# A transformer block on one core: first transfer moved to ScalarE's queue, five hand-written instruction orders changed

## Chip, core and metric

The kernel runs on one NeuronCore of one Trainium2 chip. Its time is the device time of one execution in microseconds (us). The five engines (TensorE, VectorE, ScalarE, GpSimd, SyncE) have instruction queues of their own, each in order, and meet through semaphores. In the profile they are PE, DVE, ACT, POOL and SP; PEld is TensorE's loading of weights, SPq and ACTq are the issues of transfers by SyncE and ScalarE.

## What is computed

The input x has 16 images of 256 tokens with 256 features, float32. Cut to what matters:

```python
mod = silu(c) @ wmod                     # per image: sa, ca, ga, sb, cb, gb
h = layernorm(x) * (1 + ca) + sa
q, k, v = h @ Wq, h @ Wk, h @ Wv         # 16 heads of 16; rotary on q and k
attn = lightning_attention(q, k, v)      # decayed causal products, a state carried over chunks
x = x + ga * (rms_norm(attn) @ Wo)
h = layernorm(x) * (1 + cb) + sb
x = x + gb * (h @ weight.T + top-2 of 8 low-rank experts (rank 16), chosen by softmax(h @ router))
```

ga and gb are first kept away from zero: at least 0.25 in size, with their sign.

## The kernel before

Everything is float32. The large products are done in three passes: an operand is split into a high part (rounded to the type that TensorE multiplies in one pass) and a low part, and high x high, high x low and low x high are added (`mm3`). One image b is the unit. Its way is: stats1, mean1 (VectorE), moments1 (ScalarE), spreads1 (the power -0.5, GpSimd), norm1 (ScalarE), t1 (transposition on TensorE), h_full and h_high (ScalarE), h_low (GpSimd: the low part, hTlo), then on TensorE project(b, 0), project(b, 1) (queries and keys of a half of the tokens each) and values(b). rot and rotate (VectorE, GpSimd) and plain_dims (ScalarE) do the rotary step, t2 transposes again, qk_evac copies out. scores(b) are the products of queries and keys, mask(b, 0) and mask(b, 1) (VectorE) multiply them by the decay, kv and take_state make the chunk states, inter(b) is the part through the states, and pv(b, 0), pv(b, 1) multiply the masked products of a half with the values. These values lie in a spread form, vx, which four transfers issued by SyncE (spread_values) write. Then square, a_high (ScalarE), a_low (VectorE), square_sum (GpSimd), sum_squares, out_proj (TensorE), gate_attention, add_attention. The experts' stage follows: stats2 to norm2, t4, h2_full, h2_high, h2_low, f1 (router and first low-rank product), the choice of two on VectorE, weigh, t5, z_high, z_low, base, lora_b, gate_experts, add_experts, store.

A round i holds scores(i) of one image, project(i + 2, ·) of a later one, out_proj(i - 2), and the experts of image i - 7 and i - 8. Each queue's order is written by hand: a prologue (rounds 0 and 1), a loop `for i in range(2, 13)`, and a list for what is left after it. Between queues nothing but semaphores sets an order. PSUM's eight banks are shared by a fixed rotation (`BANKS`, `take`): scores(b) may begin when a_low(b - 1) has freed bank 6, and inter(b) when both masks of b are done. The first products of TensorE (first_modulations, line 387) need csilu, ident and the first part of wmod. The weights' high and low parts are made once, by split_high and split_low on VectorE, at `i == 3` for wbase (two instructions of 128x512) and at `i == 4` for wb (128x256), at the end of those rounds; base(0) in round 8 is the first to read them. Bytes of the first transfers: X[b] 256 KB each, each part of wmod 512, wqkv 768, ident 64, cT 16.

Of the kernel before, what the change touches and what calls it, by code (L numbers as in the profile page):

```python
# [23 lines left out]
P = 128  # L24
NB = 16
NT = 2
E = 256
# [55 lines left out]
def build(nc, a):  # L83
    ctx = ExitStack()
    with ctx:
# [136 lines left out]
        def _(sp):  # L222
# [69 lines left out]

            spread_values(0)
            load(8)
            store_gates()
# [4 lines left out]
            for i in range(2, 13):  # L300
                spread_values(i)
                load(i + 8)
                attention_gate(i - 1)
                experts_gate(i - 7)
                store(i - 10)

            store(3)
            attention_gate(12)
            spread_values(13)
# [3 lines left out]
            experts_gate(6)  # L313
            store(5)
            spread_values(15)
            experts_gate(7)
            experts_gate(8)
            store(6)
            attention_gate(14)
            store(7)  # L320
            experts_gate(9)
            experts_gate(10)
            store(8)
            store(9)
            attention_gate(15)
            experts_gate(11)
            experts_gate(12)
            store(10)
            experts_gate(13)
            store(11)  # L330
# [11 lines left out]
        def _(pe):  # L342
# [283 lines left out]
            scores(0)  # L626
# [5 lines left out]
            project(2, 0)  # L632
            project(2, 1)
            t1(3)
# [8 lines left out]
            project(3, 0)  # L643
            t1(4)
            project(3, 1)

            for i in range(2, 13):
# [12 lines left out]
                pv(i, 1)  # L660
                project(i + 2, 0)
# [17 lines left out]
            project(15, 0)  # L679
            base(5)  # L680
            project(15, 1)
            lora_b(5)
            scores(14)
            values(15)
            t4(7)
            out_proj(12)
            t5(6)
            t2(15)
            f1(7)
            kv(15)  # L690
            inter(14)
# [1175 lines left out]
```

## Time and profile before

| | us |
|---|---|
| median of 3 runs | 263.89 (263.78 to 263.92) |
| the profiled execution | 263.3 |
| its span, first to last instruction | 261.5 |
| TensorE busy in it | 244.3 (93%) |
| VectorE, ScalarE, GpSimd busy | 202.4, 196.1, 178.8 |
| TensorE's granted clock, mean | 1.000 |

The span is 1.8 us shorter than the profiled execution's time. A busy share is a mean over the whole span; TensorE's products are pipelined, and the end of one is modelled.

### The profile page before, as it was taken

Reading aid. Unit: us, or ns where it says so; the run is one execution under the profiler, and the core shown is the slowest. Engines: PE = TensorE matmul, PEld = TensorE weight load, DVE = VectorE, ACT = ScalarE, POOL = GpSimd, SP = SyncE. Lnnn points to the kernel's source line nnn. Section 1 sums busy time; section 2 is a strip of 40 time slices with the busy share of each in tenths; the row PEclk is TensorE's granted clock in tenths of the full one; section 3 lists DMA queues with packets and bytes.
Section 4 is the critical chain, followed back from the end, with each engine's and each line's share of the span. In section 5 each row is a group of like instructions: output and inputs, shape, how many; then the busy total and the mean of one; then the engine's idle time right before and its main releaser. Section 6 shows DMA issues by size and latency. Waiting matters only on the chain.

```text
span 261.5 us, 11466 instructions
## 1 busy us (share of the span) xinstructions
PE 244.3 (93%) x4392; PEld 218.9 (84%) x4392; DVE 202.4 (77%) x679; ACT 196.1 (75%) x482; POOL 178.8 (68%) x235
## 2 busy tenths in 40 slices
PE   0999798999798999999999999899999999999984
PEld 0778687889697888989898998789899999999973
DVE  2598686778797887989697896848597889798873
ACT  2559888788777889999789797868758785685740
POOL 4279445859476686969396776838476776997863
PEclk9999999999999999999999999999999999999999
DMA  6993303032221403112011040401321110324232
GB/s 188 392 336 80 108 8 90 26 93 48 62 73 33 100 18 112 45 45 60 6 44 40 20 107 3 122 7 60 104 73 55 58 47 18 119 74 140 63 117 85
DMA packets 25381, 21.43 MB, mean 82 GB/s; under 512 B 2528, under 2 KB 24160, under 8 KB 25328
## 3 DMA queue, kind: packets, MB, share of 16 engines
q1 hardware_dynamic: 25040, 20.51, 26.5%
q8 instruction: 35, 0.57, 0.9%
q10 hardware_dynamic: 288, 0.19, 0.2%
q14 instruction: 18, 0.15, 0.2%
HBM read 12.28 MB, written 4.23 MB: 63 GB/s over the span
## 4 chain that ended last, share of the span: by engine, by line
PE 80%; POOL 6%; issue 6%; DVE 4%; DMA 2%; ACT 1%; SPq 0%; DVEq 0%; POOLq 0%; ACTq 0%
PE ps L344 52%; PE ps L347 18%; PE ps L446 5%; PE ps L404 2%; PE ps L559 2%; DMA wmod<-in_wmod 2%; POOL h2Tlo L1148 2%; POOL rstd L1096 1%; POOL X L1177 1%; POOL X L1170 1%; PE ps L525 1%; POOL hTlo L1139 1%; DVE aTlo L1421 1%; DVE pT L1410 0%; DVE rotc L1362 0%
## 5 line engine op out<-in xcount | busy, mean ns | idle before, releaser
L1114 POOL TENSOR_TENSOR qk<-rotc,rots 128x256 f32<-128x256 f32 x32 | 23.7, 741 | 42.9 <-DVE rots L1365 42.9
L344 PE MATMUL ps<-wqkv_hi,hThi 128*128 128x512 f32 (+1 forms) x128 | 47.1, 368 | 0.2 <-POOL hTlo L1139 0.2
L344 PE MATMUL ps<-wqkv_lo,hThi 128*128 128x512 f32 (+1 forms) x128 | 43.2, 338 | 0.0
L344 PE MATMUL ps<-wqkv_hi,hTlo 128*128 128x512 f32 (+1 forms) x128 | 43.2, 338 | 0.0
L1410 DVE TENSOR_TENSOR pT<-ps,dmask 128x1024 f32<-128x1024 f32 x32 | 37.7, 1219 | 6.4 <-PE ps L344 6.4
L1096 POOL TENSOR_TENSOR rstd<-ve,half 128x2 f32<-128x2 f32 x32 | 23.1, 723 | 9.0 <-ACT neg L766 9.0
L344 PEld LDWEIGHTS ps<-wqkv_hi,hThi 128*128 128x128 f32 x128 | 24.1, 188 | 5.4 <-issue 2.4
L1362 DVE TENSOR_TENSOR rotc<-ps,small 128x256 f32<-128x256 f32 x32 | 13.5, 421 | 17.5 <-PE ps L344 17.4
L344 PEld LDWEIGHTS ps<-wqkv_hi,hTlo 128*128 128x128 f32 x128 | 24.1, 188 | 2.9
L1170 POOL TENSOR_TENSOR X<-X,up 128x512 f32<-128x512 f32 x16 | 20.6, 1286 | 7.1 <-DVE up L1443 7.1
L344 PEld LDWEIGHTS ps<-wqkv_lo,hThi 128*128 128x128 f32 x128 | 24.1, 188 | 1.6
L1177 POOL TENSOR_TENSOR X<-X,up 128x512 f32<-128x512 f32 x15 | 19.3, 1287 | 8.7 <-DVE up L1549 8.7
L845 ACT ACTIVATE qk<-ps 128x256 f32<-128x256 f32 x32 | 12.2, 382 | 14.9 <-DVE rots L1365 14.7
L1127 POOL TENSOR_TENSOR kd<-qk,small 64x256 f32<-64x256 f32 (+1 forms) x32 | 20.7, 650 | 2.6 <-ACT qk L845 0.4
L1139 POOL TENSOR_TENSOR hTlo<-hT,hThi 128x512 fp32r<-128x512 f32 x16 | 21.1, 1321 | 1.6 <-ACT hThi L817 1.6
L344 PEld LDWEIGHTS ps<-q_m,kT 32*64 32x64 f32 x1024 | 15.6, 130 | 7.2 <-issue 6.9
L344 PE MATMUL ps<-q_m,kT 32*64 32x128 f32 x1024 | 19.4, 278 | 2.3 <-DVE aTlo L1421 2.3
L1148 POOL TENSOR_TENSOR h2Tlo<-wmod,h2Thi 128x512 fp32r<-128x512 f32 x16 | 20.7, 1293 | 1.1 <-ACT h2Thi L836 1.1
L347 PE MATMUL ps<-pT,vx 128*32 128x64 f32 x1024 | 20.3, 230 | 1.1 <-issue 1.1
L881 ACT ACTIVATE q_m<-ps,small 128x512 f32<-128x512 f32 x32 | 20.2, 687 | 0.0
L347 PEld LDWEIGHTS ps<-pT,vx 128*32 128x32 f32 x1024 | 18.3, 151 | 1.5 <-issue 1.3
L347 PE MATMUL ps<-wbase_hi,h2Thi 128*128 128x256 f32 x64 | 19.1, 299 | 0.3 <-DVE up L1549 0.2
(115 smaller groups left out, 780.6 us busy)
## 6 DMA issues: line engine op xcount, KB each, us to landing
X<-in_x SPq DMA_DIRECT2D x16, 256.0 KB, 4.5
vx<-v SPq DMA_DIRECT2D x64, 64.0 KB, 2.1
out<-X SPq DMA_DIRECT2D x15, 256.0 KB, 2.3
gate_a<-gates_dram SPq DMA_DIRECT2D x16, 128.0 KB, 3.6
gate_b<-gates_dram SPq DMA_DIRECT2D x16, 128.0 KB, 3.0
wmod<-in_wmod SPq DMA_DIRECT2D x3, 512.0 KB, 6.1
wqkv<-in_wqkv SPq DMA_DIRECT2D x1, 768.0 KB, 7.5
dmask<-in_dmask SPq DMA_DIRECT2D x1, 512.0 KB, 9.1
```

Source lines behind the costliest of these rows:

```text
L344: return pe.matmul(out, lhsT, rhs, start=start, stop=stop)
L347: return pe.matmul(out, lhsT, rhs, start=start, stop=stop, skip_group_check=True)
L881: last = act.activation(q_m[b % 2][:, :, :, :, x, :].rearrange("p t n f q -> p t (n f) q"), q[:, :, 1].rearrange("p t (m q) -> p t m q", q ...
L1096: pool.tensor_tensor(rstd[p][:], ve[p][:], half[:], ALU.pow).then_inc(S[f"rstd{x}_done"], 1)
L1114: pool.tensor_tensor(qk[t][b % 2][:, :, :, 0:8].rearrange("p w h d -> p (w h) d"), rotc[t][:], rots[t][:], ALU.add).then_inc(S[f"rotadd{t} ...
L1127: pool.tensor_tensor(kd[b % 2][rows, t], qk[t][b % 2][rows, 1], kdecay[rows].unsqueeze(2).broadcast_to([rows.stop, H, D]), ALU.mult).then_ ...
L1139: pool.tensor_tensor(hT_s[b % 2][1][:], hT[b % 2][:], hT_s[b % 2][0][:].bitcast(F32), ALU.subtract).then_inc(S["hT_split"], 1)
L1148: pool.tensor_tensor(h2T_s[b % 2][1][:], h2T[b % 2], h2T_s[b % 2][0][:].bitcast(F32), ALU.subtract).then_inc(S["h2T_split"], 1)
L1170: pool.tensor_tensor(X[:, b], X[:, b], up[b % 2][:], ALU.add).then_inc(S["x1_done"], 1)
L1177: pool.tensor_tensor(X[:, b], X[:, b], up2[b % 2][:], ALU.add).then_inc(S["out_done"], 1)
L1362: dve.tensor_tensor(rotc[t][:], x[:, :, 0:8], rcos[:, t].unsqueeze(1).broadcast_to([P, 2 * H, 8]), ALU.mult)
L1410: dve.tensor_tensor(pT[t][:].rearrange("p f r n x q -> p (f r) (n x q)"), scores_ps[:, :, t * NH * 2 * C:(t + 1) * NH * 2 * C], dmask[:], ...
```

## The change

- wmod's first part becomes the first transfer of ScalarE's queue, ahead of ident, and leaves SyncE's. wqkv is issued before X[1].
- store_gates() comes before spread_values(0) on SyncE.
- The prologues of all five queues have another order. On TensorE t1(1) comes after project(0, 1), and t1(2) after scores(0).
- wbase's split_high and split_low move from the end of round 3 into round 2, those of wb from the end of round 4 into rounds 5 and 6.
- In rounds 10 and 11 project(i + 2, 0) stands between pv(i, 0) and pv(i, 1).
- The loops end at 11, and round 12 with all that follows is written out in another order on every queue.

No computation is added or left out.

```diff
@@ -231,10 +231,9 @@
 
             wmod_dram = a["wmod"].rearrange("(k p) n -> p k n", p=P)
             load(0)
-            sp.dma_start(wmod[:, :, 0:2 * E], wmod_dram[:, :, 0:2 * E]).then_inc(S["wmod1_loaded"], 16)
             sp.dma_start(wmod[:, :, 2 * E:4 * E], wmod_dram[:, :, 2 * E:4 * E]).then_inc(S["wmodg_loaded"], 16)
+            sp.dma_start(wqkv[:], a["wqkv"].rearrange("(k p) n -> p k n", p=P)).then_inc(S["wqkv_loaded"], 16)
             load(1)
-            sp.dma_start(wqkv[:], a["wqkv"].rearrange("(k p) n -> p k n", p=P)).then_inc(S["wqkv_loaded"], 16)
             load(2)
             load(3)
             sp.dma_start(wmod[:, :, 4 * E:], wmod_dram[:, :, 4 * E:]).then_inc(S["wmod2_loaded"], 16)
@@ -290,44 +289,48 @@
                 sp.dma_start(gates_dram, gates16).then_inc(S["gates_stored"], 16)
                 sp.wait_ge(S["gates_stored"], 16)
 
+            store_gates()
             spread_values(0)
             load(8)
-            store_gates()
             spread_values(1)
             load(9)
             attention_gate(0)
 
-            for i in range(2, 13):
+            for i in range(2, 12):
                 spread_values(i)
                 load(i + 8)
                 attention_gate(i - 1)
                 experts_gate(i - 7)
                 store(i - 10)
 
...
@@ -611,27 +614,27 @@
             first_modulations()
             t1(0)
             gates()
-            t1(1)
             project(0, 0)
             project(0, 1)
+            t1(1)
+            second_shifts()
             values(0)
-            second_shifts()
+            second_scales()
+            t2(0)
             project(1, 0)
-            t2(0)
-            second_scales()
             values(1)
             kv(0)
             project(1, 1)
+            scores(0)
             t1(2)
-            scores(0)
             t2(1)
             inter(0)
             kv(1)
             pv(0, 0)
             pv(0, 1)
             project(2, 0)
+            t1(3)
             project(2, 1)
-            t1(3)
             scores(1)
             values(2)
             t2(2)
@@ -641,10 +644,10 @@
             pv(1, 0)
             pv(1, 1)
             project(3, 0)
+            project(3, 1)
             t1(4)
-            project(3, 1)
-
-            for i in range(2, 13):
+
+            for i in range(2, 12):
                 scores(i)
                 values(i + 1)
                 t4(i - 7)
@@ -657,19 +660,41 @@
                 kv(i + 1)
                 sum_squares(i - 1)
                 pv(i, 0)
-                pv(i, 1)
-                project(i + 2, 0)
+
+                if i in (10, 11):
+                    project(i + 2, 0)
+                    pv(i, 1)
+                else:
+                    pv(i, 1)
+                    project(i + 2, 0)
                 t1(i + 3)
                 base(i - 8)
                 project(i + 2, 1)
 
+            lora_b(3)
+            scores(12)
+            t4(5)
+            values(13)
+            out_proj(10)
+            f1(5)
+            t5(4)
+            sum_squares(11)
+            t2(13)
+            project(14, 0)
+            inter(12)
+            kv(13)
+            pv(12, 0)
+            pv(12, 1)
+            project(14, 1)
+            base(4)
+            t1(15)
             lora_b(4)
+            t4(6)
             scores(13)
             values(14)
-            t4(6)
             out_proj(11)
+            t5(5)
             f1(6)
-            t5(5)
             t2(14)
...
             lora_b(7)
-            t4(10)
+            out_proj(14)
+            f1(10)
             t5(8)
-            f1(9)
+            sum_squares(15)
+            t4(11)
             base(8)
-            pv(15, 0)
-            pv(15, 1)
             lora_b(8)
-            f1(10)
-            sum_squares(15)
+            f1(11)
             t5(9)
-            t4(11)
+            t4(12)
             base(9)
+            t5(10)
             lora_b(9)
-            t5(10)
-            f1(11)
-            t4(12)
+            out_proj(15)
+            f1(12)
+            t4(13)
             base(10)
+            t5(11)
             lora_b(10)
-            t4(13)
-            f1(12)
-            t5(11)
-            out_proj(15)
+            f1(13)
             base(11)
-            f1(13)
+            t5(12)
             lora_b(11)
-            t5(12)
             t4(14)
             base(12)
+            t5(13)
             lora_b(12)
             f1(14)
-            t5(13)
+            t4(15)
             base(13)
-            t4(15)
             lora_b(13)
+            t5(14)
             f1(15)
-            t5(14)
             base(14)
             lora_b(14)
             t5(15)
...
 
         @block.scalar
         def _(act):
+            act.dma_start(wmod[:, :, 0:2 * E], a["wmod"].rearrange("(k p) n -> p k n", p=P)[:, :, 0:2 * E]).then_inc(
+                S["wmod1_loaded"], 16)
             act.dma_start(ident[:], a["ident"]).then_inc(S["ident_loaded"], 16)
             act.wait_ge(S["c_loaded"], 16)
             act.activation(ctmp[:, 0], cT[:], ACT.Exp, scale=-1.0).then_inc(S["c_exp"], 1)
...
@@ -1177,31 +1220,31 @@
                 pool.tensor_tensor(X[:, b], X[:, b], up2[b % 2][:], ALU.add).then_inc(S["out_done"], 1)
 
             spreads1(0)
+            h_low(0)
             spreads1(1)
-            h_low(0)
             spreads1(2)
+            rotate(0, 0)
+            spreads1(3)
+            decayed_keys(0, 0)
+            rotate(0, 1)
             h_low(1)
-            rotate(0, 0)
-            rotate(0, 1)
+            scale_wo()
             decayed_keys(0, 1)
-            decayed_keys(0, 0)
-            spreads1(3)
+            spreads1(4)
             rotate(1, 0)
-            scale_wo()
             decayed_keys(1, 0)
-            spreads1(4)
             rotate(1, 1)
             decayed_keys(1, 1)
             h_low(2)
+            spreads1(5)
             rotate(2, 0)
             decayed_keys(2, 0)
+            square_sum(0)
             rotate(2, 1)
             h_low(3)
-            square_sum(0)
             decayed_keys(2, 1)
-            spreads1(5)
-
...
-            add_attention(12)
-            root_mean_square(13)
+            square_sum(14)
+            add_experts(6)
             add_attention(13)
-            spreads2(11)
-            add_experts(6)
-            square_sum(14)
+            h2_low(8)
+            h2_low(9)
+            root_mean_square(14)
+            square_sum(15)
+            add_experts(7)
             spreads2(12)
-            h2_low(8)
-            root_mean_square(14)
-            add_experts(7)
-            h2_low(9)
+            add_attention(14)
             h2_low(10)
-            square_sum(15)
             add_experts(8)
-            add_attention(14)
             spreads2(13)
             root_mean_square(15)
+            h2_low(11)
             add_experts(9)
-            h2_low(11)
+            add_attention(15)
+            spreads2(14)
+            add_experts(10)
             h2_low(12)
-            add_experts(10)
-            spreads2(14)
...
+            silu()
             stats1(0)
             mean1(0)
-            silu()
+            take_modulations(0)
+            split_high(1, wqkv[:, :, qk_columns], [w[:, :, qk_columns] for w in wqkv_s], "wqkv_loaded", 16)
             stats1(1)
-            take_modulations(0)
+            stats1(2)
             mean1(1)
-            split_high(1, wqkv[:, :, qk_columns], [w[:, :, qk_columns] for w in wqkv_s], "wqkv_loaded", 16)
-            stats1(2)
             split_low(1, wqkv[:, :, qk_columns], [w[:, :, qk_columns] for w in wqkv_s])
             split_high(2, wqkv[:, :, v_columns], [w[:, :, v_columns] for w in wqkv_s], "wqkv_loaded", 16)
-            split_low(2, wqkv[:, :, v_columns], [w[:, :, v_columns] for w in wqkv_s])
             mean1(2)
             stats1(3)
             rot(0, 0)
+            split_low(2, wqkv[:, :, v_columns], [w[:, :, v_columns] for w in wqkv_s])
             mean1(3)
             stats1(4)
             rot(0, 1)
             mean1(4)
             take_gates()
-            rot(1, 0)
             stats1(5)
             mean1(5)
+            rot(1, 0)
             decayed_queries(0)
             take_modulations(1)
             take_state(0)
             rot(1, 1)
             mask(0, 0)
             mask(0, 1)
+            split_high(3, wo[:], [w[:] for w in wo_s], "wo_scaled", 1)
+            stats1(6)
+            split_low(3, wo[:], [w[:] for w in wo_s])
             take_state(1)
             decayed_queries(1)
-            stats1(6)
             rot(2, 0)
             a_low(0)
-            split_high(3, wo[:], [w[:] for w in wo_s], "wo_scaled", 1)
+            rot(2, 1)
             mean1(6)
-            rot(2, 1)
             mask(1, 0)
             mask(1, 1)
-            split_low(3, wo[:], [w[:] for w in wo_s])
             mean_square(0)
+            decayed_queries(2)
             take_state(2)
-            decayed_queries(2)
             rot(3, 0)
 
-            for i in range(2, 13):
+            for i in range(2, 12):
                 a_low(i - 1)
+                if i == 2:
+                    split_high(4, wbase[:], [w[:] for w in wbase_s], "w2_loaded", 16 * 4)
                 rot(i + 1, 1)
                 mask(i, 0)
                 mask(i, 1)
                 gate_experts(i - 9)
                 stats2(i - 3)
+                if i == 2:
+                    split_low(4, wbase[:], [w[:] for w in wbase_s])
                 gate_attention(i - 2)
                 z_low(i - 8)
                 largest_logit(i - 7)
+                if i == 5:
+                    split_high(5, wb[:], [w[:] for w in wb_s], "w2_loaded", 16 * 4)
                 stats1(i + 5)
                 logit_differences(i - 7)
                 logits_less_max(i - 7)
                 experts_ahead(i - 7)
                 expert_ranks(i - 7)
                 first_two(i - 7)
+                if i == 6:
+                    split_low(5, wb[:], [w[:] for w in wb_s])
                 mean2(i - 3)
                 mean_square(i - 1)
                 sum_of_two(i - 7)
@@ -1619,121 +1681,138 @@
                 expert_weights(i - 7)
                 weigh(i - 7)
                 rot(i + 2, 0)
-                if i == 3:
-                    split_high(4, wbase[:], [w[:] for w in wbase_s], "w2_loaded", 16 * 4)
-                    split_low(4, wbase[:], [w[:] for w in wbase_s])
-                if i == 4:
-                    split_high(5, wb[:], [w[:] for w in wb_s], "w2_loaded", 16 * 4)
-                    split_low(5, wb[:], [w[:] for w in wb_s])
-
...
```

The rest of the diff is of the same kind: the same calls in another order on SyncE, ScalarE, GpSimd and VectorE, above all after the loop.

## Rows read from the trace of the kernel before

**Rows 1.** The page: busy time of an engine; fetches of instructions, packets and MB.
```profile
PE 244.3 (93%) x4392; PEld 218.9 (84%) x4392; DVE 202.4 (77%) x679; ACT 196.1 (75%) x482; POOL 178.8 (68%) x235
...
q8 instruction: 35, 0.57, 0.9%
```

**Rows 2.** Timeline, all engines, 0 to 16 us: start us, duration, engine, line, operation.
```profile
0.72 0.44 ACTq L752 DMA_DIRECT2D ident<-in_ident  x1
...
1.75 0.46 SPq L234 DMA_DIRECT2D wmod<-in_wmod  x1
...
5.66 0.19 DVE L1283 TENSOR_TENSOR csilu<-cT,ctmp 128x32 f32<-128x32 f32 x1
...
6.42 3.57 PE L344 MATMUL ps<-csilu,wmod 128*128 128x16 f32 x16 [6.42 <-DMA wmod<-in_wmod]
...
10.80 0.69 DVE L1307 CAST wqkv_hi<-wqkv 128x1024 fp32r<-128x1024 f32 x1 [0.33 <-DMA wqkv<-in_wqkv]
...
11.55 0.75 DVE L1320 BATCH_NORM_STATS2 stat<-X 128x6 f32<-128x256 f32 x2
...
12.22 1.21 DVE L1311 TENSOR_TENSOR wqkv_lo<-wqkv,wqkv_hi 128x1024 fp32r<-128x1024 f32 x1
...
14.62 0.50 PE L344 MATMUL ps<-wqkv_hi,hThi 128*128 128x512 f32 x1 [0.15 <-POOL hTlo L1139]
```

**Rows 3.** TensorE's timeline, rounds 0 to 5 (in brackets the idle time before).
```profile
30.88 0.58 PE L347 MATMUL ps<-qdT,state 64*64 64x64 f32 x24 [0.94 <-DVE pT L1410]
...
36.46 1.35 PE L344 MATMUL ps<-q_m,kT 32*64 32x128 f32 x64
...
40.73 0.31 PE L344 MATMUL ps<-ones,wmod 128*32 128x1 f32 x16 [0.44 <-POOL wmod L1155]
...
47.09 1.21 PE L344 MATMUL ps<-q_m,kT 32*64 32x128 f32 x64
...
57.85 1.21 PE L344 MATMUL ps<-q_m,kT 32*64 32x128 f32 x64
...
70.03 1.20 PE L344 MATMUL ps<-q_m,kT 32*64 32x128 f32 x64 [1.36 <-DVE aTlo L1421]
...
81.83 1.20 PE L344 MATMUL ps<-q_m,kT 32*64 32x128 f32 x64 [0.98 <-DVE aTlo L1421]
```

**Rows 4.** TensorE's timeline, rounds 10 to 12 and the tail.
```profile
143.76 1.21 PE L344 MATMUL ps<-q_m,kT 32*64 32x128 f32 x64
...
158.28 1.21 PE L344 MATMUL ps<-q_m,kT 32*64 32x128 f32 x64
...
168.99 0.48 PE L347 MATMUL ps<-pT,vx 128*32 128x64 f32 x13 [1.13 <-issue]
...
174.25 1.21 PE L344 MATMUL ps<-q_m,kT 32*64 32x128 f32 x64
...
250.16 0.39 PE L347 MATMUL ps<-wb_hi,zThi 128*128 128x256 f32 x1 [0.48 <-DVE zTlo L1537]
```

**Rows 5.** Windows: engines' busy time, then clock, DMA share, GB/s.
```profile
4.00:5.00 1.00, 0.00 (x0) 0.00 (x0) 0.83 (x3) 0.00 (x0) 0.00 (x0) 1.00 1.04 334
```

**Rows 6.** The chain that ended last, round 11: start us, us, what.
```profile
171.51 1.42 PE ps L347 x12
```

**Rows 7.** SyncE's timeline of issues, 19 to 50 us.
```profile
24.50 0.50 SPq L290 DMA_DIRECT2D gates_dram<-up  x1
26.99 2.54 SPq L285 DMA_DIRECT2D vx<-v  x4
```

**Rows 8.** VectorE's timeline at the end of round 3.
```profile
68.06 1.11 DVE L1311 TENSOR_TENSOR wbase_lo<-wbase,wbase_hi 128x512 fp32r<-128x512 f32 x1
69.10 0.68 DVE L1421 TENSOR_TENSOR aTlo<-ps,aThi 128x512 fp32r<-128x512 f32 x1
```

**Rows 9.** Transfers that began between 166.6 and 167.6 us, by queue.
```profile
q8 instruction: 1, 0.02, 6.0%
```

**Rows 10.** Windows: PE, PEld, DVE, ACT, POOL busy in the tail.
```profile
220.00:240.00 20.00, 19.88 (x269) 19.28 (x268) 17.22 (x73) 13.50 (x36) 18.38 (x20) 1.00 0.31 97
```

More of the change, by code:

```diff
@@ L305, in _ @@
                 store(i - 10)
+            store(2)
+            experts_gate(5)
             store(3)
+            spread_values(12)
+            attention_gate(11)
+            spread_values(13)
             attention_gate(12)
-            spread_values(13)
             store(4)
@@ L679, in _ @@
             project(15, 0)
+            project(15, 1)
+            out_proj(12)
             base(5)
-            project(15, 1)
+            scores(14)
+            t4(7)
+            values(15)
             lora_b(5)
[L683 to L686, printed above, removed]
+            f1(7)
             t5(6)
             t2(15)
-            f1(7)
+            inter(14)
             kv(15)
-            inter(14)
             sum_squares(13)
@@ L958, in _ @@
             qk_evac(1)
+            norm1(4)
             a_high(0)
@@ L1216, in _ @@
                 h2_low(i - 7)
+            root_mean_square(10)
+            add_experts(2)
+            square_sum(11)
+            spreads2(7)
             add_experts(3)
+            rotate(13, 1)
+            rotate(13, 0)
+            decayed_keys(13, 0)
+            h_low(14)
+            decayed_keys(13, 1)
+            add_attention(10)
+            spreads2(8)
+            root_mean_square(11)
+            rotate(14, 1)
+            add_experts(4)
             rotate(14, 0)
+            h2_low(5)
+            decayed_keys(14, 1)
             square_sum(12)
-            add_experts(4)
-            rotate(14, 1)
-            decayed_keys(14, 1)
-            root_mean_square(11)
             decayed_keys(14, 0)
@@ L1621, in _ @@
                 rot(i + 2, 0)
-                if i == 3:
-                    split_high(4, wbase[:], [w[:] for w in wbase_s], "w2_loaded", 16 * 4)
-                    split_low(4, wbase[:], [w[:] for w in wbase_s])
-                if i == 4:
-                    split_high(5, wb[:], [w[:] for w in wb_s], "w2_loaded", 16 * 4)
-                    split_low(5, wb[:], [w[:] for w in wb_s])
-            a_low(12)
+            a_low(11)
+            rot(13, 1)
+            gate_experts(3)
+            mask(12, 0)
@@ new lines, in _ @@
+            mask(12, 1)
+            gate_attention(10)
+            largest_logit(5)
+            mean_square(11)
+            z_low(4)
+            logits_less_max(5)
+            logit_differences(5)
+            experts_ahead(5)
+            expert_ranks(5)
+            rot(14, 0)
+            first_two(5)
+            sum_of_two(5)
+            decayed_queries(13)
+            take_state(13)
+            a_low(12)
+            one_over_sum(5)
+            expert_weights(5)
+            rot(14, 1)
@@ L1630, in _ @@
+            stats2(9)
+            weigh(5)
             gate_experts(4)
-            rot(14, 1)
+            stats2(10)
             mask(13, 0)
             mask(13, 1)
-            stats2(10)
-            mean2(10)
             gate_attention(11)
+            z_low(5)
             largest_logit(6)
+            logits_less_max(6)
             logit_differences(6)
-            z_low(5)
+            mean2(9)
+            stats2(11)
             experts_ahead(6)
             mean_square(12)
+            mean2(10)
```

239 lines of the change are left out of this document (128 added, 111 removed).

## Prediction

> **What bounds the kernel now.** I read the page first. TensorE is busy 244.3 of 261.5 us, 93%, and no other engine comes near it [rows 1]. The change takes away no product and adds none, so its worth lies in TensorE's 17.2 us of idle time alone. Where is it? I went through TensorE's timeline for holes. It begins at 6.42, waiting for the transfer of the modulations' weights [rows 2], and after its last product the last gate, add and store still have to run. What an order can reach lies between, in few places: 0.94 before round 0's inter-chunk products, 0.44 before round 1's sums of squares, 1.36 before scores(4), 0.98 before scores(5) [rows 3], 1.13 in round 11 and 0.48 near the end [rows 4]. Between them are rounds with no hole: from scores(2) to scores(3) are 57.85 - 47.09 = 10.76 us [rows 3], the price of a round while the experts' stage has not begun. I use it as the yardstick: what a neighbour takes beyond it is stall.
>
> **The start.** One transfer moves: wmod's first part leaves SyncE's queue, where its issue stood at 1.75, and takes the place of ident on ScalarE's, at 0.72 [rows 2]. That is 1.03 us earlier, the upper bound. It can't all come through. The engines of the transfers are full from 4 us on (share 1.04, 334 GB/s [rows 5]), and wmod now runs beside SyncE's queue, where before it had it nearly to itself. With even sharing, up to 256 KB of the gates' weights (which used to stand behind it) pass before its last byte: 256 KB at 334 GB/s is 0.75 us. ident, for which TensorE also waits, now stands behind it on the same queue: 64 KB, 0.2 us. So the lower bound is 1.03 - 0.95, about 0.1. I take 0.6, the middle. csilu is no obstacle: it was ready at 5.85 [rows 2] and silu() now comes first on VectorE. The first product starts near 5.8.
>
> Does that reach the projections? From the first product to project(0, 0) are 14.62 - 6.42 = 8.2 us, and the last wait in them was for GpSimd's hTlo [rows 2]. 5.8 + 8.2 = 14.0. The other arm is VectorE's: wqkv comes ahead of X1 and behind nothing of wmod's first part in its queue, so 256 KB less stand ahead of it, 0.75 us by the same rate, and its cast starts at 10.05 instead of 10.80. After the cast (0.75 to the next start) the new order has stats1(1), stats1(2) (0.75 each) and mean1(1) (I take 0.25) before split_low(1), 1.21 [rows 2]: 10.05 + 0.75 + 1.5 + 0.25 + 1.2 = 13.75. The later is 14.0: **0.6 us**, bounds 0.1 to 1.0.
>
> A rule of the Trainium skill speaks against this part: "DMA: Bandwidth & Descriptors", section "Rules for kernel authors", says that spreading transfers over the issuing engines doesn't help their rate, since all run on the same 16 engines and interleave, and saves issue time only. The trace's full share agrees so far [rows 5]. By that rule alone the gain would be my lower bound.
>
> **Rounds 0 and 1.** X1's landing is now behind 768 KB of wqkv, 2 us later, so all of image 1 comes later up to project(1, ·). The order makes room: t1(1) moves behind project(0, 1), and second_shifts, values(0), second_scales and t2(0) come before project(1, 0). Walking the five queues with such durations I get hTlo(1) at about 21.3 and TensorE's need of it at 21.5, so it just fits; if image 1 is 1 us late, up to 0.8 us of stall stand there. What is won: from scores(0) the way to inter(0) is fixed by the two masks on VectorE, which held TensorE 0.94 before 30.88 [rows 3]; t1(2), some 0.45, now fills part of that hole instead of lying ahead of scores(0). Round 1 took 47.09 - 36.46 = 10.63 [rows 3]. It has no out_proj, and 12 products of 256 columns take 1.42 [rows 6], so 10.76 - 1.42 = 9.34 would do: 1.3 of stall, of which the 0.44 before the sums of squares is named. square_sum(0) now comes before rotate(2, 1) on GpSimd, and take_state and the split of Wo change places on VectorE. I take 0.45 + half of 1.3, less 0.2: **0.9 us**, bounds -0.6 (the holes stay, and image 1 is late) and +1.6.
>
> On SyncE store_gates(), with its wait for gates_done, moves ahead of spread_values(0). Before, the store was issued at 24.50 and four issues of vx took 2.54 [rows 7]. With the gates ready at about 22.3 (my walk) and the same way from the store's issue to the first of those issues, 26.99 - 24.50 = 2.5, the landing is waited for until 24.9 and the four issues put vx(0) near 29.5. pv(0, 0) came a us after 30.88, so I cost this at nothing; if take_gates comes 2 us late, that cover is gone and 0.5 us shows.
>
> **The splits.** At the end of round 3 wbase's low part, 1.11 us, stands right before a_low(3) at 69.10, and scores(4) waits for that a_low at 70.03 [rows 3, 8]: from 57.85 on, 12.18 us against 10.76, 1.42 lost. wb's split does it in round 4: 81.83 - 70.03 = 11.80, 1.04 lost. The change puts each half alone into the middle of rounds 2, 5 and 6. Which work hides it there? VectorE next owes the masks; in round 2 rot(3, 1) and the masks come some 0.6 later, while values, out_proj and t2, more than twice 1.42 us of products [rows 6], still stand between scores and pv. An a_low is no longer behind a split. **2.4 us**, bounds 1.4 (a half still leans on a mask or a_low) and 2.46.
>
> **Rounds 10 and 11.** Here the halves of pv are parted by project(i + 2, 0). From 143.76 to 158.28 are 14.52, and from 158.28 to 174.25 are 15.97: round 11 alone lost 1.45, in the hole inside pv before 168.99 [rows 4]. Nothing of the data ended it. Both halves' masks were made long before, and the products stopped after the 51st. But one block of TensorE's instructions was being fetched in just that stretch [rows 9]: there are 35 such blocks of 16 KB for 8784 products and weight loads [rows 1], one for each 250 or so. Just before the hole stand t2, inter, kv, sum_squares and 51 products of pv, 8 + 24 + 24 + 16 + 51 = 123 products or about 250 instructions with their loads, in some 3 us: its quickest stretch. My reading is that the fetch, begun as the block before was entered, came 1.3 us after it was needed. The six products of project(13, 0) in the middle, 512 columns each and so as long as 12 of 256, are only 12 instructions but 1.42 us [rows 6]: they stretch the same block by what was missing. The block's edge depends only on the count of instructions, which the change leaves alone up to there. **1.3 us**, bounds 0 and 1.45. In round 10 no hole existed, so the same edit is worth nothing; pv's second half ends 1.4 us later and a_low(10) keeps t1, base and the second projection as cover, over 2.8 us by [rows 6].
>
> The skill's "Runtime: NRT & Kernel Launch", "Instruction fetch mechanics", says that blocks of 256 instructions are fetched while the one before runs, and calls the cost of crossing mostly hidden. By it this hole would have another cause and stay.
>
> **The tail.** From round 12 on all five queues are re-ordered. TensorE is busy 19.88 of 20 us from 220 to 240, GpSimd 18.38 [rows 10], and the one hole of size is the 0.48 before lora_b(13) [rows 4]. t5(13) now comes before lora_b(12), which should close it; a GpSimd so full can as well give back more. **0.2 us**, bounds +0.6 and -1.5.
>
> **Sum.** 0.6 + 0.9 + 2.4 + 1.3 + 0.2 = 5.4 us. The profiled execution took 263.3 us for its 261.5 of span, 0.6 under the median of the runs; 263.3 - 5.4 = 257.9, and from the median 263.89 the forecast is **258.5 us**.
>
> **Rivals.** (1) The fetch isn't the cause of round 11's hole, or it hits another place, since the order after round 12 makes new quick stretches (kv(15), pv(14), scores(15)): the 1.3 goes, 259.8. For it: one hole in 35 blocks is a rare thing. Against: no datum ends it. Chance 0.14. (2) The start gives nothing and the holes of rounds 0 and 1 only move, because wmod shares the full engines and image 1 is late: 1.5 less, 260.0. This is the case of the skill's rule above. Chance 0.15. (3) The tail hands back 1.5 to 3 us through GpSimd's queue, where adds that wait for TensorE stand ahead of the next image's root: about 261. Chance 0.09. (4) The other sign: the same mechanism at every one of images 12 to 15. spreads2(b) stands behind an add_experts that waits for a lora_b, and t4(b) waits for spreads2(b). Each such turn must cost 1.35 us more than now to eat 5.4, from there on it decides; at 1.6 each the time is 264.9. Against it: GpSimd has 1.6 us left in 20 and TensorE has base and lora_b products to fill with. Chance 0.05. (5) The splits lean on another wait: 1 of the 2.4 is lost, 259.5. Chance 0.07. The rest, 0.50, is the forecast.
>
> **Range and chances.** All good ends together: 1.0 + 1.6 + 2.46 + 1.45 + 0.6 = 7.1, 256.8. Rivals 1, 2 and 5 fall within 260.0, two of them at once give 261.3. I give 256.6 to 261.4. A measurement of this kernel tells some 0.2% from no change. Faster by more: 0.92; within: 0.03; slower: 0.05, rival 4.
>
> **What would show it.** First product of TensorE at 5.3 to 6.3, project(0, 0) near 14.0; scores(2) 1 to 2 us before 47.09; both rounds after scores(3) at 10.76; no hole inside pv(11); from scores(12) to the end of the span no more than the 261.5 - 174.25 = 87.25 us of before [rows 4]. The prediction is wrong if TensorE waits anew in rounds 2 to 9, or if GpSimd's adds hold t4 in the tail.

## The result, and the profile after

| | before | after |
|---|---|---|
| median of 18 runs each, us | 263.69 (262.63 to 264.33) | 261.44 (260.72 to 263.08) |
| profiled execution, its span | 263.3, 261.5 | 261.58, 259.8 |

The ratio is 0.9924, 95% interval [0.9911, 0.9937]: faster by 0.76%, 2.0 us off 263.69, or 2.2 by the medians. The forecast was 258.5, range 256.6 to 261.4; the time lies just above the range, and less than half of the 5.4 us came.

The page says little of it: TensorE's busy time rose by 2.2 us with the same products. My reading is that short holes and slower stretches count as busy: the eight products of gates() alone went from 2.91 to 3.60 us, below.

```profile
PE 246.5 (95%) x4392; PEld 218.8 (84%) x4392; DVE 202.7 (78%) x679; ACT 195.2 (75%) x482; POOL 178.9 (69%) x235
```

The reading that works is TensorE's timeline, from scores(i) to scores(i + 1). These are the starts of scores(0), (1), (2), (3), (4), (5), then (10), (11), (12) and (15), with the holes and waits that matter between them; they answer to [rows 3, 4]:

```profile
27.25 1.21 PE L347 MATMUL ps<-q_m,kT 32*64 32x128 f32 x64
...
30.97 0.58 PE L350 MATMUL ps<-qdT,state 64*64 64x64 f32 x24 [0.67 <-DVE pT L1464]
...
36.56 1.22 PE L347 MATMUL ps<-q_m,kT 32*64 32x128 f32 x64
...
41.25 0.58 PE L350 MATMUL ps<-qdT,state 64*64 64x64 f32 x24 [0.72 <-ACT vk L893]
...
46.88 1.20 PE L347 MATMUL ps<-q_m,kT 32*64 32x128 f32 x64
...
53.05 0.69 PE L347 MATMUL ps<-vk,kd 64*64 64x64 f32 x24 [0.56 <-issue]
...
58.42 1.21 PE L347 MATMUL ps<-q_m,kT 32*64 32x128 f32 x64
...
69.21 1.21 PE L347 MATMUL ps<-q_m,kT 32*64 32x128 f32 x64
...
79.96 1.21 PE L347 MATMUL ps<-q_m,kT 32*64 32x128 f32 x64
...
141.97 1.21 PE L347 MATMUL ps<-q_m,kT 32*64 32x128 f32 x64
...
156.80 1.21 PE L347 MATMUL ps<-q_m,kT 32*64 32x128 f32 x64
...
172.33 1.21 PE L347 MATMUL ps<-q_m,kT 32*64 32x128 f32 x64
...
212.40 1.69 PE L347 MATMUL ps<-q_m,kT 32*64 32x128 f32 x64
```

Stretch by stretch against [rows 3, 4], in us (minus is gained):

| stretch | before | after | difference | forecast |
|---|---|---|---|---|
| start to scores(2) | 47.09 | 46.88 | -0.21 | -1.5 |
| round 2 | 10.76 | 11.54 | +0.78 | 0 |
| rounds 3 and 4 | 23.98 | 21.54 | -2.44 | -2.4 |
| round 10 | 14.52 | 14.83 | +0.31 | 0 |
| round 11 | 15.97 | 14.82 | -1.15 | -1.3 |
| round 12 to the end | 87.25 | 88.18 | +0.93 | -0.2 |

Round 11 and the tail need one correction: lora_b(3), 0.71 us, now stands ahead of scores(12), so 15.53 is counted as 14.82 and the tail's 87.47 as 88.18. The sum is -1.78; the spans differ by 1.7, the rest lies in rounds 5 to 9. Four differences weren't forecast as they came: the start, round 2, round 10 and the tail. The experiments go through them.

### The profile page after: what moved, and what is told of

It is laid out like the page before. It is cut to its first block, busy times and chain, and to the rows that moved or that the text cites. A ratio compares the mean times of both kernels' runs of the same rounds, so it can differ in the third digit from the quotient of the medians.

```text
span 259.8 us, 11466 instructions
## 1 busy us (share of the span) xinstructions
PE 246.5 (95%) x4392; PEld 218.8 (84%) x4392; DVE 202.7 (78%) x679; ACT 195.2 (75%) x482; POOL 178.9 (69%) x235
## 4 chain that ended last, share of the span: by engine, by line
PE 90%; DVE 3%; DMA 2%; issue 2%; ACT 2%; POOL 0%; SPq 0%; DVEq 0%; ACTq 0%; POOLq 0%
PE ps L347 56%; PE ps L350 22%; PE ps L449 5%; PE ps L407 3%; PE ps L562 3%; DMA X<-in_x 2%; PE ps L528 1%; DVE up L1603 1%; DVE pT L1464 0%; ACT q_m L908 0%; ACT xn L810 0%; DVE stat L1374 0%; DVE X L1876 0%; POOL rstd L1139 0%; ACT vk L893 0%
## 5 line engine op out<-in xcount | busy, mean ns | idle before, releaser
L1170 POOL TENSOR_TENSOR kd<-qk,small 128x256 f32<-128x256 f32 (+1 forms) x32 | 19.9, 622 | 2.9 <-POOL qk L1157 1.1
L822 ACT ACTIVATE wmod<-ps,modT 128x256 f32<-128x256 f32 x32 | 16.2, 558 | 4.4 <-PE ps L562 4.3
```

The source lines that it names most:

```text
L822: last = act.activation(dst[:, n, :], bank(use)[:, n * NT * P:(n + 1) * NT * P], ACT.Identity, bias=modT[:, shift, n, b:b + 1], scale=modT ...
L1170: pool.tensor_tensor(kd[b % 2][rows, t], qk[t][b % 2][rows, 1], kdecay[rows].unsqueeze(2).broadcast_to([rows.stop, H, D]), ALU.mult).then_ ...
```

## Experiments

Each was timed against the kernel before on the same chip; a ratio is to that kernel, with its 95% interval. e1 to e4 ran on one chip, e5 to e11 on a second, e12 on a third. Each has one profile; seven of these (the changed kernel, e1, e2, e3, e5, e6, e12) have the same code up to project(0, 0), and it begins there between 13.98 and 14.62 us, scores(0) between 26.76 and 27.86. So a start differs by some tenths from profile to profile without any edit. Nothing is left out of the computation in any of them; e4, e8 and e11 add products whose results aren't used. "Rounds" are read from each kernel's own timeline.

**e1_gate_first: round 2.** VectorE's timeline of the changed kernel shows what kv(3) waited for at 53.05:

```profile
50.39 1.78 DVE L1365 TENSOR_TENSOR wbase_lo<-wbase,wbase_hi 128x512 fp32r<-128x512 f32 x1
...
52.09 0.86 DVE L1497 SCALAR_TENSOR_TENSOR up<-ps,rrms,gate_a 128x256 f32<-128x256 f32 x2
```

For the 0.56 us before kv(3) the profile names no releaser. But kv(3) takes the PSUM bank that gate_attention(0) reads; that stands behind the low split and ends at 52.95, 0.1 before kv(3).

```diff
-                if i == 2:
-                    split_low(4, wbase[:], [w[:] for w in wbase_s])
                 gate_attention(i - 2)
+                if i == 2:
+                    split_low(4, wbase[:], [w[:] for w in wbase_s])
```

> The changed kernel, with split_low(4) in round 2 put behind gate_attention(0) instead of ahead of it. Theory: round 2 (from scores(2) to scores(3)) went from 10.76 to 11.54 us because the products of kv(3) need the PSUM bank that out_proj(0) filled and gate_attention(0) empties, and that instruction now stands behind a subtraction of 1.78 us. Then round 2 comes back to 10.8, the idle 0.56 before kv(3) is gone, and the time falls by 0.7. Rival: rot(3, 1), late by the cast ahead of it, or an instruction fetch holds kv(3); then round 2 stays at 11.5 and the time does too.

Measured: 260.64, ratio 0.9888 [0.9854, 0.9922]. VectorE:

```profile
51.58 0.88 DVE L1497 SCALAR_TENSOR_TENSOR up<-ps,rrms,gate_a 128x256 f32<-128x256 f32 x2 [0.74 <-issue]
52.37 0.68 DVE L1365 TENSOR_TENSOR wbase_lo<-wbase,wbase_hi 128x512 fp32r<-128x512 f32 x1
```

Round 2 is 58.01 - 47.24 = 10.77, and kv(3) follows inter(2) without a hole. So the split's place was the cause, and 0.77 is its price; the median fell by 0.8, as expected. The split itself, no longer beside GpSimd's hTlo (50.33 to 51.61 in the changed kernel), takes 0.68 in place of 1.78.

**e2_only_11, e3_whole_pv: the parted halves.** Parting in round 11 alone, and in neither.

```diff
-                if i in (10, 11):
+                if i in (11,):        # e2_only_11
+                if i in ():           # e3_whole_pv
```

> The changed kernel with the projection between the halves of pv in round 11 alone; round 10 runs them one after the other. Theory: parting the halves costs two more changes between the two kinds of products, some 0.3 us a round, and round 10 had no hole to close. Round 10 falls from 14.83 to 14.5, round 11 stays at 15.53. Rival: the 0.31 in round 10 comes from elsewhere (the later queues' order) and stays.

> The changed kernel with both halves of pv together in rounds 10 and 11. Theory of the late instruction fetch: the hole of some 1.4 us inside pv(11) comes back at the same instruction as in the kernel before, round 11 goes from 15.53 to about 16.65, round 10 falls to 14.5, the time rises by about 0.8. Rival: the hole came from traffic of transfers that the rest of the order has changed; then it does not come back, round 11 is 15.2 and the time falls by 0.6.

Measured: e2 261.05, ratio 0.9903 [0.9871, 0.9936], round 10 at 14.49; e3 261.50, ratio 0.9915 [0.9876, 0.9954], round 10 at 14.53. So the parting costs round 10 0.31, where I had costed nothing. Round 11 is the surprise: without parting it took 15.57 in e3 (lora_b(3) included), not 16.65, against 15.53 in the changed kernel, and the time stayed (261.50 for 261.44) where 0.8 more was expected. pv(11) has a hole at the same instruction as before, but of 0.26 us and not 1.36 (from start to start):

```profile
164.92 1.62 PE L350 MATMUL ps<-pT,vx 128*32 128x64 f32 x64
```

The fetch for that stretch, read from the packets of the instruction queue, ran from 163.31 to 164.59 in e3 and landed 8.1 us after scores(11); in the kernel before it ran from 166.68 to 167.64 and landed 9.4 after. In both the hole ended some 1.4 us after the landing (at 166.06 and 168.99). Over all the kernels profiled here, e4 left out, this fetch landed 6.7 to 9.6 us after scores(11), in the changed kernel 9.3, in e1 8.1, in e5 6.8, though the instructions of round 11 are the same in these three. What sets the fetch's beginning I haven't found, nor whether it differs between executions of one kernel.

**e4_26_small: is it the fetch?** The kernel before, with 26 products of one column before the first wait. They add 104 instructions (a float32 product is two loads and two products), so every later instruction moves 104 places in its block, and no data are touched.

```diff
+            pe.wait_ge(S["const_done"], 2)
+            for _ in range(26):
+                mm(ps[0:1, BANK["F1"], 0:1], ones[:], ones[:])
             pe.wait_ge(S["ident_loaded"], 16)
```

> The kernel before with 26 one-column products into an unread corner of PSUM and one wait ahead of TensorE's first wait, where it idles for 5 us anyway: 53 more instructions. It leaves nothing out. A round has 565 instructions, 53 more than two blocks of 256. Theory of the fetch: the edge of a block that lay inside pv(11) now lies inside pv(10), so the hole of 1.1 to 1.4 us moves from round 11 to round 10: round 10 (from scores(10) to scores(11)) goes from 14.52 to about 15.9 and round 11 from 15.97 to 14.5, the time stays. Rival, something of round 11 itself (its transfers, its data): the hole stays in round 11.

Measured: 267.73, ratio 1.0156 [1.0105, 1.0206]. The hole of round 11 is gone (14.50), and there are new ones, none of which the kernel before has; TensorE's timeline:

```profile
0.90 1.44 PE L344 MATMUL ps<-ones 128*1 128x1 f32 x52 [0.90 <-POOL eps L1081]
...
44.35 0.41 PE L347 MATMUL ps<-pT,vx 128*32 128x64 f32 x10 [0.43 <-issue]
...
56.80 0.34 PE L347 MATMUL ps<-pT,vx 128*32 128x64 f32 x2 [1.30 <-issue]
...
69.65 0.50 PE L344 MATMUL ps<-wqkv_hi,hTlo 128*128 128x512 f32 x1 [0.38 <-issue]
...
215.12 0.47 PE L347 MATMUL ps<-pT,vx 128*32 128x64 f32 x12 [0.56 <-issue]
```

I numbered TensorE's instructions (loads, products and its semaphore instructions) in order of start. The four holes stand at number 1217, 1729, 2241 and 8129, to within one, that of the kernel before at 6337: they differ by multiples of 256. The times say the same: nine holes of this kind (four here, one each in the kernel before, the changed kernel, e3, e6 and e7) ended 1.27 to 1.49 us after the last fetch before them had landed. That settles the kind: they lie at the edges of the blocks that are fetched, and which edge falls into a quick stretch depends on the count of instructions ahead. I had expected the hole to move into round 10 and the time to stay; my count of the shift was for one load and one product each, so neither the place nor the price was foretold, only the kind. 104 harmless instructions that ran in a stretch of waiting made the kernel 1.56% slower. The changed kernel has its own small one, scores(15) above at 1.69 for 1.21, before number 8129.

**e5_tail_before: the tail.** Everything up to round 11 as changed, round 12 and the rest in the order of before (the lists after the loops of all five queues).

> The changed kernel up to round 11, and behind it round 12 and the tail of the kernel before, on all five queues. Theory: the new tail loses some 0.9 us against the old one (87.47 us from scores(12) to the end with 0.71 of work less in it, against 87.25), by the two changes of pv(15)'s halves (0.3), a wait of 0.4 before base(5), a fetch in scores(15) of 0.36. Then the time is 0.6 to 1.0 below the changed kernel's, 260.6. Rival: the tail is bound by GpSimd and the two orders are worth the same; 261.4.

Measured: 261.21, ratio 0.9902 [0.9874, 0.9930]. From scores(11) to the end 102.07 us against 103.0 in the changed kernel and 102.5 to 102.6 in e1, e2 and e3, which have the changed tail but not the hole in scores(15). So by the profiles the tail's +0.93 is 0.4 of that hole and 0.5 of the order. TensorE waits in it in few places (0.30 at 210.38 for qdT, 0.50 at 253.22 for z; 0.48 at 248.19 for zTlo and 0.48 for z with the old one), so the 0.5 is mostly spread in products that follow each other less closely; I have not traced it further. The medians of e5 and the changed kernel (261.21 and 261.44, where 260.6 was expected) lie too close to tell this; it rests on the profiles, in which e5 reached scores(0) 0.6 later.

**e6_start_only, e7_queue_only: the start.** e6 has everything ahead of the loops as changed and the loops and tail of before; e7 is the kernel before with the transfer moved alone:

```diff
             load(0)
-            sp.dma_start(wmod[:, :, 0:2 * E], ...)
...
+            act.dma_start(wmod[:, :, 0:2 * E], ...)
             act.dma_start(ident[:], a["ident"]).then_inc(S["ident_loaded"], 16)
```

> Everything of the change ahead of the loops (first transfers, the five prologues), with the loops and tails of the kernel before. Theory: all that the start and rounds 0 and 1 give is what the changed kernel shows at scores(2), 46.9 against 47.09, so 0.2 us and the time is 263.5; an instruction fetch may add or take up to 1.3. Rival: the start did give the 1.5 that I forecast and something else took it back later; then 262.3 with scores(2) near 45.6.

> The kernel before with one transfer moved: wmod's first part is ScalarE's first, ahead of ident. Theory: TensorE begins 0.5 us earlier, but X0 shares the transfer engines with it and lands 1 to 1.8 us later, so xn(0) and with it t1(0) gain nothing: project(0, 0) at 14.4 to 14.7, time 263.7. Rival: the loss of X0 in the changed kernel comes from wqkv ahead of X1; then X0 lands near 4.2 here and project(0, 0) is at 14.0.

Measured: e6 263.13, ratio 0.9967 [0.9944, 0.9989]; e7 264.91, ratio 1.0043 [1.0027, 1.0059]. e6's profile has project(0, 0) at 13.98 and scores(2) at 46.38, 0.71 before the kernel before, and its time is 0.7 lower: better than the 0.2 that I expected from the changed kernel's profile, and half of the 1.5 that I forecast. In e7 I had expected project(0, 0) at 14.4 to 14.7 and no change of time; it came at 16.01. VectorE and TensorE of e7:

```profile
5.90 0.75 DVE L1321 BATCH_NORM_STATS2 stat<-X 128x6 f32<-128x256 f32 x2 [5.90 <-DMA X<-in_x]
...
7.43 0.19 DVE L1284 TENSOR_TENSOR csilu<-cT,ctmp 128x32 f32<-128x32 f32 x1
7.72 1.65 PE L343 MATMUL ps<-csilu,wmod 128*128 128x16 f32 x7 [7.72 <-DVE csilu L1284]
```

X0, before on the chip at 4.14, now comes at 5.90: two queues share the transfers' engines. stats1(0) stands ahead of csilu on VectorE in that order, so the first product begins at 7.72, 1.3 us later than before. The transfer alone is a loss of 1.1 us.

**e8_warm_64: a rate of TensorE.** In the changed kernel the 16 first products took 3.60 us, and the eight of gates() 3.60, 0.43 apart. In the kernel before the last of these eight stand 0.22 apart, which makes gates() 2.91 there. The granted clock reads 1.00 in all these stretches, so this column doesn't show the difference, but half the spacing is what the higher of the two levels would give. e8 is the changed kernel with 64 products of constants before the first wait:

```diff
+            pe.wait_ge(S["warm_set"], 1)
+            for _ in range(64):
+                mm(ps[0:64, BANK["F1"], 0:48], warm[:], warm[:, 0:48])
```

> The changed kernel with 64 more products of a constant 128x64 tile ahead of TensorE's first wait, results unread: 256 instructions, a whole block, so no block edge moves. Theory: TensorE's clock is at the lower of its two levels up to about 14.5 in the changed kernel (products of 256 columns start 0.43 apart, and 0.21 in the last three of the kernel before), because it has been idle until 5.9; with work from 1 us on, the first modulations take 1.9 instead of 3.6 us, the gates' 1.7 instead of 3.5, project(0, 0) starts 1 to 1.5 us earlier, when hTlo or the split is ready, and the time falls by about 1. Rival: the chain X0, xn, hT bounds the start; then the first products go quicker but project(0, 0) comes no earlier than 14.0 and the time is the same.

```profile
0.97 10.36 PE L348 MATMUL ps<-warm 128*64 128x48 f32 x128 [0.97 <-DVE warm L1335]
11.26 1.96 PE L348 MATMUL ps<-csilu,wmod 128*128 128x16 f32 x16
13.06 0.64 PE L411 MATMUL ps<-ident,xn 128*128 128x128 f32 x4
13.63 1.90 PE L348 MATMUL ps<-wmod,csilu 128*16 128x256 f32 x8
17.89 0.50 PE L348 MATMUL ps<-wqkv_hi,hThi 128*128 128x512 f32 x1 [2.36 <-POOL hTlo L1186]
```

Measured: 264.86, ratio 1.0042 [1.0020, 1.0063]. The first products run at nearly twice the rate after it (1.96 for 3.60, gates 1.90 for 3.60), but the added ones lasted until 11.3, and what TensorE gained it then waited for hTlo. The rate isn't what holds project(0, 0) in the changed kernel either: in e3, with the same start, the last of the eight stood 0.22 apart (gates() took 2.78), and TensorE then waited 0.80 for hTlo and began project(0, 0) at 14.36.

**e9_queue_back, e10_best_parts, e11_short_warm, e12_best_queue.** e9 is the changed kernel with the transfer back on SyncE behind X0 and ident first on ScalarE. e10 puts together e1's order, e2's parting, e5's tail and e9's queues. e11 adds shorter products to e10 (64, 32 columns of weights, 12 moving). e12 is e10 with the changed kernel's queues.

> The changed kernel with one part of the change undone: the modulations' weights are again the second transfer of SP's queue, behind X0, and ident is again ScalarE's first; the new order of the first norms, the splits, rounds 10 and 11 and the tail stay as changed. Theory A: the transfer on ScalarE's queue delays X0 (5.89 us against 4.14 before), so that norm 0 and the first transposes come late and what the first product gains is lost again. Then X0 lands at 4.1 to 4.3, the first product starts at 6.4, t1(0) does not wait for xn, and the first scores start 0.3 to 1.0 earlier than in the changed kernel's profile (27.25): at 26.3 to 27.0; the time is 260.5 to 261.2. Rival B: only the sum of bytes in flight counts, and the order of queues gives nothing: first scores at 27.2 to 27.5, time 261.4. Rival C: the new place of the transfer does help (0.6, as predicted): first scores at 27.9, time 262.0.

> The parts that the profiles so far speak for, in one kernel: the modulations' weights on SP's queue as before; the gate ahead of the fourth split in round 2; the splits; parting only in round 11; round 12 and the tail in the order of before. If the terms add (0.8 for the gate, 0.3 for round 10, 0.5 to 0.9 for the tail, 0 to 0.8 for the queue, off 261.4) the time is 258.7 to 260. Rival: they overlap (the tail's end is set by another engine whatever TensorE gains before it), and the time stays at 260.4 to 260.8.

> The kernel of e10_best_parts with 64 products of constants (32 columns of weights, 12 moving columns) on TensorE while it waits for the first weights, 256 instructions, so that the later instructions keep their places in the blocks that the fetch brings. Theory: TensorE enters its first real products at the higher of its clock's levels; the first modulations take 2.0 us in place of 3.6 and gates 1.9 in place of 2.9, project(0,0) starts up to 2 us earlier or is then set by the hTlo cast on GpSimd (0.5 to 1.2 us earlier). Time 0.5 to 1.5 us below e10_best_parts. Rival 1: so narrow products do not raise the clock, no difference within 0.2. Rival 2: the products run longer than the wait for the first weights (about 5 us) or what they gain is waiting for the cast of wqkv, and the time is the same or higher.

> The kernel of e10_best_parts with the changed kernel's queues: the modulations' weights as ScalarE's first transfer. Theory: with the changed order of the first norms (csilu ahead of the statistics of X0) the transfer is worth what its undoing cost there (262.11 against 261.4, scores(0) at 27.76 against 27.13 to 27.86 in the others), so the first scores come near 27.3 in place of 27.86 and the time is 259.4 to 259.9, the lowest of all. Rival: the difference between e9_queue_back and the changed kernel is scatter between calls, and the time stays at 260.0 to 260.4.

| | median, us | ratio | scores(0) |
|---|---|---|---|
| e9 | 262.11 | 0.9941 [0.9920, 0.9962] | 27.76 |
| e10 | 260.18 | 0.9875 [0.9849, 0.9901] | 27.86 |
| e11 | 262.07 | 0.9942 [0.9922, 0.9961] | 28.93 |
| e12 | 259.62 | 0.9849 [0.9823, 0.9875] | 27.34 |

My theory for e9 failed. X0 is there by 4.05, but nothing gets earlier by it: the first products wait for wmod until 6.22, t1(0) starts at 9.63 as in the changed kernel (9.66), and hTlo on GpSimd now runs beside wqkv_lo on VectorE and takes 2.35 us; TensorE waits 1.03 for it:

```profile
6.22 3.56 PE L348 MATMUL ps<-csilu,wmod 128*128 128x16 f32 x16 [6.22 <-DMA wmod<-in_wmod]
14.99 0.50 PE L348 MATMUL ps<-wqkv_hi,hThi 128*128 128x512 f32 x1 [1.03 <-POOL hTlo L1181]
```

So with silu() first the move seems worth about 0.6 us (262.11 to 261.44; 260.18 to 259.62), and without it costs 1.1. The 0.6 is not certain: both pairs agree, but the intervals overlap, e10 and e12 ran on different chips, and e5, with the changed start, had scores(0) at 27.86, no earlier than e9 and e10. e10 came 0.2 above the range expected for it. e11's products took 7.00 us instead of the hoped 5, delayed the first real one to 7.87, and left the 16 at 3.60 us: such narrow ones do nothing for their rate. Rival 2 of its expectation came, 1.9 above e10. e12, inside its expectation, is the lowest of all, 1.8 us below the changed kernel. Its rounds 2, 10 and 11 take 10.77, 14.48 and 14.80.

## Why the prediction was wrong

It erred in the sum: 5.4 forecast, 1.7 came by the spans, 2.2 by the medians. Two of its own signs of being wrong came, a new wait in rounds 2 to 9 and a tail above 87.25. By its own steps:

- **The start: the direction was right, the size too large, and a step was left out.** The first product came at 5.89 (forecast 5.8) and wqkv's cast at 9.73 (10.05). But X0 lands at 5.89 for 4.14, which I hadn't walked, so t1(0) waits for xn, and hTlo, made from it, is there only at 14.11. project(0, 0) is at 14.22, not 14.0; the seven profiles with this start have it at 13.98 to 14.62, so 0 to 0.6 was won of the 0.6 that I took. The later arm is still GpSimd's hTlo, as I had it; the eight products of gates(), at the lower rate throughout, end no sooner. By e6's time the start and rounds 0 and 1 together are worth 0.7, by the changed kernel's profile 0.21. TensorE's and VectorE's rows, to be held against [rows 2]:

```profile
5.89 0.75 DVE L1374 BATCH_NORM_STATS2 stat<-X 128x6 f32<-128x256 f32 x2 [1.09 <-DMA X<-in_x]
5.89 3.60 PE L347 MATMUL ps<-csilu,wmod 128*128 128x16 f32 x16 [5.89 <-DMA ident<-in_ident]
...
9.66 1.11 PE L407 MATMUL ps<-ident,xn 128*128 128x128 f32 x4 [0.17 <-ACT xn L810]
...
9.73 0.68 DVE L1361 CAST wqkv_hi<-wqkv 128x1024 fp32r<-128x1024 f32 x1
10.70 3.60 PE L347 MATMUL ps<-wmod,csilu 128*16 128x256 f32 x8
...
14.22 0.74 PE L347 MATMUL ps<-wqkv_hi,hThi 128*128 128x512 f32 x1
...
17.36 0.60 PE L407 MATMUL ps<-ident,xn 128*128 128x128 f32 x4
```

The last row is the step left out. t1(1) used to run at 13.83 in the kernel before, ahead of project(0, 0), while TensorE waited for hTlo anyway: it was free. Behind project(0, 1) its 0.44 to the next start lie on the path. The prediction names the move and doesn't cost it.

- **Rounds 0 and 1: mis-sized.** Forecast 0.9. From project(0, 0) to scores(2) are 32.66 us after and 32.47 before; without t1(1), 0.25 gained. The waits for a mask and for the value block vk, 0.67 and 0.72 above, stayed; of 2.16 us of named holes before (0.94 and 0.44 in [rows 3], 0.51 and 0.27 beside them) 1.58 are left. I had taken half of round 1's excess without naming what would end it.
- **store_gates and vx: costed at nothing,** and no wait for vx shows in round 0 or 1.
- **The splits: right where they left, missed where they arrived.** 2.44 for 2.4 in rounds 3 and 4, with rounds of 10.79 and 10.75. But round 2 lost 0.78 (e1: 0.77). The prediction asked what the mask and a_low wait for, and not what gate_attention, directly behind the split, frees: a PSUM bank. It is rival 5, for which I gave 0.07.
- **Round 11: the mechanism right, the size in part luck.** The hole in pv(11) is gone, 1.15 of 1.3, and its cause is the fetch (e4). But what the parting is worth hangs on when the fetch lands. The products stop 9.35 us after scores(11) in the kernel before and in e3; with the parting the same instruction comes at 10.91. With the changed kernel's landing at 9.28 I estimate the hole without it at 9.28 + 1.4 - 9.35 = 1.3 us; with e3's landing at 8.15 it was 0.26, and the parting saved 0.04 in the round. In the three kernels with the old loops (before, e6, e7) the hole was 1.36, 1.63 and 1.63. Rival 1's other half came as well: a small hole at another block's edge, in scores(15), 0.4.
- **Round 10: wrong,** 0.31 for nothing, undone by e2.
- **The tail: wrong sign,** +0.93 for -0.2, inside its bound of 1.5.

The failed steps, read from the one profile of the changed kernel, are thus the start with rounds 0 and 1 (1.29 short, or 0.8 by e6), the tail (1.13), round 2 (0.78), round 10 (0.31) and round 11 (0.15): 5.4 - 3.66 = 1.74. Two were steps left out: what gate_attention frees behind the split, and the price of parting a pv. Two were sizes: the start with rounds 0 and 1, of which I know t1(1) and X0, and the tail, of which 0.4 is a fetch and 0.5 stays open. My range took such losses for alternatives; four came together.

On the two rules of the Trainium skill. "DMA: Bandwidth & Descriptors", "Rules for kernel authors", says that spreading transfers over issuing engines interleaves them and saves issue time only. X0's landing at 5.89 for 4.14 agrees with the interleaving; the time alone came out otherwise, since the move lost 1.1 us where silu() came second (e7) and seems to have won 0.6 where it led, by what became early (wmod, wqkv). "Runtime: NRT & Kernel Launch", "Instruction fetch mechanics", calls the fetch mostly hidden. Most edges here are, but measured holes of 0.26 to 1.63 us at them decide differences of this size.

## What to carry to other kernels

When work is moved into a gap of an in-order queue, cost the instruction directly behind its new place by what that one frees (a buffer, a PSUM bank), not only by its result; and when a step is moved away, ask whether it ran free inside a wait. Where an engine stops in a run of quick small instructions with no data to wait for, number its instructions: holes at a constant remainder of the block's 256 point to the fetch, more so where each ends at one delay after a landing (1.3 to 1.5 us here), and a few long instructions put ahead of the edge can hide it, while any edit ahead that changes the count can bring them out elsewhere. Test the parts of a bundle alone: three parts of this one (a split, a parting, the tail's order) cost 0.3 to 0.8 us each, and the kernel without them is 1.8 faster.

## What the runs showed of the hardware

- 104 instructions added in a stretch of waiting cost 4 us in a kernel of 264, by holes of 0.66, 1.53, 0.77 and 0.79 us (from the start before to the start after) at block edges, and by what came late behind them.
- Nine holes at block edges ended 1.27 to 1.49 us after the last fetch of instructions before them had landed; and one and the same fetch landed 6.7 to 9.6 us after scores(11) in kernels that differ by a few lines.
- The spacing of TensorE's products in gates() differs by two (0.43 and 0.22) with the granted clock at 1.00 in both. Products of 48 columns ahead of the first ones brought the closer spacing from the first on (e8), those of 12 columns did not (e11).
- Where VectorE and GpSimd made low parts at once, one of them was slow, and not always the same: at the start of e9 hTlo took 2.35 us and wqkv_lo 1.19, at the start of e10, the same code up to there, 1.26 and 1.87.
